# Plain 32-bit projections from a ring of 15 weight slots, and local scores that alternate between batches

### What does this kernel compute?

```python
# x: (16, 64, 512), ctx: (16, 64, 512); a core has 2 sequences = 128 rows
# 1 local attention, 8 heads, window of 16 along the feature axis
x = x + tanh(g_xattn[0]) * local_attention(layernorm(x), ctx, Wq, Wk, Wv, Wo)      # 64x64 weights
# 2 dense layer with LoRA
h = layernorm(x)
x = x + tanh(g_ffn[0]) * (h @ kernel + bias + lora_delta(h))                        # 512x512
# 3 grouped attention, 32 query heads, 8 key heads, head size 128
h = layernorm(x)
q = rope(h @ wq)      # 512x4096: pieces q0..q7 of 512 columns
k = rope(ctx @ wk)    # 512x1024: k0, k1
v = ctx @ wv          # 512x1024: v0, v1
o = softmax(q @ k.T / sqrt(128), masked) @ v
x = x + tanh(g_xattn[1]) * (o @ wo)                                                 # 4096x512: o0..o7
# 4 router over 4 experts of rank 16, the best 2 kept
h = layernorm(x)
x = x + tanh(g_ffn[1]) * top2_experts(h, router_w, A, B)
```

### Which lines change?

No piece is split. `wh`, `wl`, `cTh`, `cTl`, `xTh`, `xTl` and all instructions that write them are gone, and the room goes to a ring of 15 slots and to a `ctxT` of its own. The k, v and q projections are four plain 32-bit products each instead of twelve in the rounded type. `RING` also stands in three places whose text isn't touched: the first loop of loads (L335) now issues 15 pieces ahead of the mask, the second (L339) begins at piece 15, and `if n == RING + 4: load_experts()` (L341) now comes after piece 19 instead of piece 11. In the local attention the scores of both sequences of a half are made together, slot by slot in turn, and the second half's scores come before the first turning of probabilities.

```diff
-RING = 7
-
-SPLIT = [use for use in USES if use[0] in ("k", "v", "q")]
...
+RING = 15
+
...
-        wh, wl = al.sb("wh", [P, PARTS, KT, D], F32R), al.sb("wl", [P, PARTS, KT, D], F32R)
-        cTh, cTl = al.sb("cTh", [P, KT, P], F32R), al.sb("cTl", [P, KT, P], F32R)
+        ctxT = al.sb("ctxT", [P, KT, P])
...
                 if n >= RING:
                     before = USES[n - RING]
-                    if before in NTH:
-                        for half in range(2):
-                            sp.wait_ge(*low_made(before, half))
-                    else:
-                        sp.wait_ge(*used(before))
+                    sp.wait_ge(*used(before))
                 sp.dma_start(ring[:, n % RING], a["weights"][n]).then_inc(w_in[n], 16)
...
-            for half in range(2):
-                split_low(dve, half, "k", 1)
...
-                if half == 0:
-                    for part in range(2):
-                        split_low(dve, part, "q", 0)
...
-            def score0(c):
-                half, b = divmod(c, SEQS)
+            def score0(half):
+
                 pe.wait_ge(s["qx_act"], ACT_HEADS * (half + 1))
                 pe.wait_ge(s["qx_dve"], (HEADS0 - ACT_HEADS) * (half + 1))
                 if half:
-                    pe.wait_ge(s["lim0"], c - SEQS + 1)
-                rows = slice(b * SEQ, b * SEQ + SEQ)
+                    pe.wait_ge(s["lim0"], SEQS * half)
                 for slot in range(SLOTS):
-
                     n, width = half * SLOTS + block_of(slot), min(STREAM, (SLOTS - slot) * SPAN)
...
+                    for b in range(SEQS):
+                        rows = slice(b * SEQ, b * SEQ + SEQ)
+                        last = pe.matmul(s0_ps[b][:, slot * SPAN:slot * SPAN + width], qx[rows, n].rearrange("p h t -> p (h t)"),
+                                         kpad[rows, n * STRETCH:n * STRETCH + width], start=True, stop=True)
+                        if slot == SLOTS - 1:
+                            last.then_inc(s["score0"], 1)
...
+            def project_context(bank, use, done, steps):
+
+                w = piece(*use)
+                if steps[0] == 0:
+                    pe.wait_ge(w_in[PLACE[use]], 16)
+                    pe.wait_ge(s["ctxT_in"], 16)
+                for k in steps:
+                    last = pe.matmul(bank[:], ctxT[:, k], w[:, k], start=(k == 0), stop=(k == KT - 1))
+                if steps[-1] == KT - 1:
+                    last.then_inc(s[done], 1)
...
             pe.wait_ge(s["k0_ev"], HALVES)
-            for c in range(CHUNKS - 1):
-                score0(c)
+            score0(0)
             pe.wait_ge(s["v0_ev"], 1)
-            turn_values(0)
+            for half in range(HALVES):
+                turn_values(half)
+            score0(1)
             turn0(0)
-            score0(CHUNKS - 1)
-            turn_values(1)
             turn0(1)
...
-                project_split(q_ps[g % 2][:], xTh, xTl, ("q", g), (s["xlo"], 1) if g == 0 else None,
-                              ("hh", "lh", "hl") if g else ("hh", "hl", "lh")).then_inc(s["q1"], 1)
+                pe.wait_ge(w_in[PLACE["q", g]], 16)
+                w = piece("q", g)
+                for k in range(KT):
+                    last = pe.matmul(q_ps[g % 2][:], xT[:, k], w[:, k], start=(k == 0), stop=(k == KT - 1))
+                last.then_inc(s["q1"], 1)
```

More of the change, by code:

```diff
@@ L165, in flamingo_gated @@
         S0 = al.sb("S0", [P, CHUNKS, SLOTS, SPAN])
-        ctxT = S0[:, CHUNKS - 1].rearrange("p (k m) n -> p k (m n)", k=KT)
         smax0, ssum0, srec0 = (al.sb(n, [P, CHUNKS, SLOTS]) for n in ("smax0", "ssum0", "srec0"))
@@ L185, in flamingo_gated @@
         cap = al.sb("cap", [P, SEQS, SEQ])
-        xTh, xTl = al.sb("xTh", [P, KT, P], F32R), al.sb("xTl", [P, KT, P], F32R)
+        xT = al.sb("xT", [P, KT, P])
         qraw, qcos, qsin, qrot = (qx[:, n * 8:n * 8 + 8].rearrange("p (i m) h t -> p i m (h t)", i=2) for n in range(4))
@@ L226, in flamingo_gated @@
             "pt0", "pt0_ev", "pv0", "part", "out0", "x1",
-            "w_hi", "w_lo_dve", "w_lo_pool", "xlo",
             "a_sum", "b_sum", "aT", "aT_ev", "b_eff", "b_ev", "shared", "ones", "t1", "t1_ev", "axT", "axT_ev", "ffn", "x2",
-            "chi", "clo", "k1", "kraw", "kcos", "ksin", "krot", "kT", "kT_ev", "v1", "v1_ev",
+            "k1", "kraw", "kcos", "ksin", "krot", "kT", "kT_ev", "v1", "v1_ev",
             "t2", "t2_ev", "q1", "qraw", "qcos", "qsin", "qrot", "qT", "qT_ev", "capped",
@@ L238, in piece @@
             return ring[:, PLACE[use] % RING]
-        def parts(use):
-            return wh[:, NTH[use] % PARTS], wl[:, NTH[use] % PARTS]
         def used(use):
@@ L249, in used @@
             return s[name], value + 1
[L251 to L274, removed]
         def slots0(c):
@@ L371, in _ @@
             act.activation(vpad[:, PAD:PAD + D], v0_ps[:], ACT.Identity, bias=bias[:, 2:3]).then_inc(s["v0_ev"], 1)
-            act.wait_ge(s["ctxT_in"], 16)
-            act.activation(cTh[:], ctxT[:], ACT.Copy).then_inc(s["chi"], 1)
             def keep_values(half):
@@ L402, in _ @@
             exp0(0)
-            split_high(act, "k", 0)
             exp0(1)
@@ L406, in _ @@
             keep_turned0(0)
-            split_high(act, "k", 1)
             exp0(2)
@@ L411, in _ @@
             exp0(3)
-            split_high(act, "v", 0)
             keep_k(0)
@@ L420, in _ @@
                .then_inc(s["aT_ev"], 1)
-            split_high(act, "q", 0)
-            split_high(act, "q", 1)
             keep_k(1)
-            split_high(act, "v", 1)
             act.wait_ge(s["t1"], 1)
@@ L430, in _ @@
             keep_kT(0)
-            split_high(act, "q", 2)
             act.wait_ge(s["t2"], 1)
-            act.activation(xTh[:].rearrange("p k n -> p (k n)"), t2_ps[:], ACT.Copy).then_inc(s["t2_ev"], 1)
+            act.activation(xT[:].rearrange("p k n -> p (k n)"), t2_ps[:], ACT.Copy).then_inc(s["t2_ev"], 1)
             def keep_q(g):
@@ L470, in _ @@
             keep_q(0)
-            split_high(act, "q", 3)
             keep_q(1)
@@ L480, in _ @@
                     keep_q(g + 2)
-                if g + 4 < GROUPS:
-                    split_high(act, "q", g + 4, halves=(0,))
                 keep_o(g)
@@ L485, in _ @@
                     exp1(g + 1)
-                if g + 4 < GROUPS:
-                    split_high(act, "q", g + 4, halves=(1,))
                 if g + 2 < GROUPS:
@@ L536, in _ @@
             pool.tensor_copy(a_all[:, :, RANK:], a_shared[:]).then_inc(s["shared"], 1)
[L537 to L543, removed]
-            for half in range(2):
-                split_low(pool, half, "v", 0)
+            for c in range(CHUNKS - 1):
+                divide0(c)
             rotate_k(0)
-            for half in range(2):
-                split_low(pool, half, "q", 1)
             norms[1].root(pool)
@@ L551, in _ @@
             norms[2].root(pool)
-            for half in range(2):
-                split_low(pool, half, "q", 2)
             def sine(g):
@@ L577, in _ @@
                     divide1(g + 1)
-                if g + 4 < GROUPS:
-                    split_low(pool, 1, "q", g + 4)
             norms[3].root(pool)
@@ L671, in _ @@
                 norms[1].add_part(dve, half, x[:, cols])
-                if half == 0:
-                    for part in range(2):
-                        split_low(dve, part, "q", 0)
             norms[1].join_parts(dve)
             norms[1].apply(dve, xn[:], x[:])
-            for half in range(2):
-                split_low(dve, half, "v", 1)
             dve.wait_ge(s["moe_in"], 48)
@@ L691, in _ @@
             norms[2].apply(dve, xn[:], x[:])
-            dve.wait_ge(s["t2_ev"], 1)
-            dve.tensor_tensor(xTl[:].rearrange("p k n -> p (k n)"), t2_ps[:], xTh[:].rearrange("p k n -> p (k n)").bitcast(F32),
-                              ALU.subtract).then_inc(s["xlo"], 1)
             dve.wait_ge(s["averaged"], 1)
@@ L752, in _ @@
             total1(0)
-            for half in range(2):
-                split_low(dve, half, "q", 3)
             for g in range(GROUPS):
@@ L766, in _ @@
                 keep_o(g)
-                if g + 4 < GROUPS:
-                    split_low(dve, 0, "q", g + 4)
             dve.wait_ge(s["out1"], GROUPS - 1)
@@ L860, in score0 @@
                 if half:
-                    pe.wait_ge(s["lim0"], c - SEQS + 1)
-                rows = slice(b * SEQ, b * SEQ + SEQ)
+                    pe.wait_ge(s["lim0"], SEQS * half)
                 for slot in range(SLOTS):
                     n, width = half * SLOTS + block_of(slot), min(STREAM, (SLOTS - slot) * SPAN)
-                    last = pe.matmul(s0_ps[b][:, slot * SPAN:slot * SPAN + width], qx[rows, n].rearrange("p h t -> p (h t)"),
-                                     kpad[rows, n * STRETCH:n * STRETCH + width], start=True, stop=True)
-                last.then_inc(s["score0"], 1)
+                    for b in range(SEQS):
```

(34 more changed lines are left out.)

### What did one profiled run look like?

One profiled execution on the slowest core, in us unless ns is written; L12 is line 12 of the kernel. 1 busy time (PEld: TensorE's weight loads), 2 busy tenths in 40 slices (PEclk: granted clock), 3 DMA queues, 4 the chain that ended last, 5 costly groups with the idle time before them and its releaser, 6 DMA issues.

```text
span 158.9 us, 2328 instructions; the slowest of 8 cores (153.5 to 158.9 us)
## 1 busy us (share of the span) xinstructions
PE 136.8 (86%) x873; PEld 98.4 (62%) x873; DVE 100.7 (63%) x179; ACT 61.3 (39%) x106; POOL 75.0 (47%) x65
## 2 busy tenths in 40 slices
PE   7389995999866967984989898999999999999953
PEld 7277994996533645873767675575758484645731
DVE  0246999948997978446265997969191908422542
ACT  3149054528366061602174458254353223310110
POOL 5100507395999902949063469936666503110010
PEclk9999998555998799998799999999999999999975
DMA  3998999999407630009998080191857000000001
GB/s 86 236 281 273 342 330 334 318 320 332 202 2 276 258 74 0 2 12 301 311 353 342 4 264 0 31 417 82 313 214 260 8 0 0 0 2 4 0 0 66
DMA packets 6615, 26.43 MB, mean 166 GB/s; under 512 B 2283, under 2 KB 3051, under 8 KB 3660
## 3 DMA queue, kind: packets, MB, share of 16 engines
q1 hardware_dynamic: 6316, 25.79, 47.4%
q10 hardware_dynamic: 288, 0.49, 1.0%
HBM read 26.02 MB, written 0.26 MB: 165 GB/s over the span
## 4 chain that ended last, share of the span: by engine, by line
PE 49%; DVE 26%; DMA 7%; POOL 7%; issue 5%; SPq 2%; ACT 2%; DVEq 0%; POOLq 0%
PE products L1063 14%; PE products L913 12%; DMA eye_r<-in_eye_r 7%; DVE wl L273 7%; PE products L866 4%; PE products L1027 3%; POOL qx L561 2%; DVE kT L607 2%; PE products L1048 2%; PE products L985 2%; PE products L1071 2%; POOL wl L273 2%; DVE xn L140 2%; DVE kpad L663 2%; DVE S L651 2%
## 5 line engine op out<-in xcount | busy, mean ns | idle before, releaser
L273 POOL TENSOR_TENSOR wl<-ring,wh 128x1024 fp32r<-128x1024 f32 x12 | 33.7, 2819 | 0.8 <-ACT wh L259 0.8
L1063 PE MATMUL products<-ring,oT 128*128 128x512 f32 x56 | 26.2, 605 | 0.0
L259 ACT ACTIVATE wh<-ring 128x1024 fp32r<-128x1024 f32 x24 | 24.3, 1049 | 0.0
L273 DVE TENSOR_TENSOR wl<-ring,wh 128x1024 fp32r<-128x1024 f32 x12 | 23.5, 1981 | 0.0
L561 POOL TENSOR_TENSOR qx<-qx,tables 128x256 f32<-128x256 f32 x16 | 12.9, 827 | 16.3 <-ACT qx L441 16.3
L866 PEld LDWEIGHTS products<-kpad,qx 64*128 64x128 f32 x128 | 17.4, 223 | 1.6 <-ACT kpad L362 1.1
L866 PE MATMUL products<-kpad,qx 64*128 64x128 f32 (+3 forms) x128 | 17.7, 308 | 0.1
L1063 PEld LDWEIGHTS products<-ring,oT 128*128 128x128 f32 x56 | 9.9, 189 | 11.4 <-issue 11.4
L566 POOL TENSOR_TENSOR S<-S,srec 128x256 f32<-128x256 f32 x8 | 7.4, 926 | 15.5 <-DVE srec L739 15.5
L727 DVE TENSOR_TENSOR S<-products,cap 128x256 f32<-128x256 f32 x8 | 3.4, 424 | 15.9 <-PE products L1027 15.9
L136 POOL TENSOR_TENSOR norm_rstd<-norm_moments,norm_power 128x1 f32<-128x1 f32 x4 | 2.2, 554 | 22.6 <-DVE norm_moments L128 22.6
(11 more groups left out here) (142 smaller groups left out, 240.8 us busy)
## 6 DMA issues: line engine op xcount, KB each, us to landing
ring<-in_weights SPq DMA_DIRECT2D x23, 1024.0 KB, 10.7
small<-in_small ACTq DMA_DIRECT2D x1, 346.0 KB, 6.3
x<-in_x SPq DMA_DIRECT2D x1, 256.0 KB, 5.4
ctx_rows<-in_ctx SPq DMA_DIRECT2D x1, 256.0 KB, 7.1
S<-in_ctxT SPq DMA_DIRECT2D x1, 256.0 KB, 9.2
tables<-in_tables SPq DMA_DIRECT2D x1, 256.0 KB, 13.0
PT<-in_router_A SPq DMA_DIRECT2D x1, 136.0 KB, 2.4
ctx_rows<-in_B SPq DMA_DIRECT2D x1, 128.0 KB, 2.7
```

The source lines that it names most:

```text
L259: act.activation(parts(use)[0][:, steps], piece(*use)[:, steps], ACT.Copy).then_inc(s["w_hi"], 1)
L273: eng.tensor_tensor(low[:, steps], piece(*use)[:, steps], high[:, steps].bitcast(F32), ALU.subtract)\
L1063: last = pe.matmul(out1_ps[:], left[:, h], w[:, h], start=(g == 0 and h == 0), stop=(g == GROUPS - 2 and h == GH - 1))
```

### How fast was the old version?

| | |
|---|---|
| measured time, median of 3 (lowest, highest) | 161.08 us (159.74, 161.29) |
| the profiled execution: its own time, its span | 160.72 us, 158.9 us |
| TensorE matmul busy | 136.8 us (86%) |
| VectorE busy | 100.7 us (63%) |
| ScalarE busy | 61.3 us (39%) |
| GpSimd busy | 75.0 us (47%) |
| DMA | 26.43 MB, of it 23 weight pieces of 1024 KB |
| low parts: GpSimd | 12 x 2819 ns = 33.7 us |
| low parts: VectorE | 12 x 1981 ns = 23.5 us |
| high parts: ScalarE | 24 x 1049 ns = 24.3 us |
| router sum on VectorE (L681) | 0.63 us, from 64.17 us |

### Faster or slower?

Slower: a run takes 8.7% more time than it did.

The kernel took 174.43 us (median of 4, 173.81 to 175.84) beside 160.98 us before: a ratio of 1.087 with a 95% interval of 1.076 to 1.098, so 13.4 us or 8.7% slower.

What follows compares the result with a forecast made beforehand. It took VectorE in the local attention, the third norm's rows, then TensorE in the group loop as bounds. 161.1 + 4.6 (later norm) + 6.6 (dearer products) - 2 (shorter waits) = 170.3 us; predicted 170, range 163 to 175 us.

Steps and rivals of the forecast that it cites:

- strongest rival: Load queue: experts land by about 55 us after all, early 14 us kept, 5 us lost in groups, 152 us; chance 0.09.
- Early gain, all lost: Local attention and dense layer: low parts leave VectorE, dense layer done at about 55 us instead of 69, gain spent waiting.
- Landing of the experts: Load queue, landing in order: expert tensors behind 20 pieces and 1.7 MB of small loads land near 74.4 us.
- From landing to the q stage: Third norm: router sum, additions with statistics, root and norm need about 3.8 us, ending at 78.2 us instead of 73.6.
- Dearer products, less shorter waits: Group loop: four plain products 3.63 us against twelve rounded 2.80, 6.6 us more over eight pieces, less some 2 us of waits.
- an unchanged end: End of the kernel: claimed unchanged, adding nothing to the sum.
- the first term: Third norm's end: 4.6 us later than before, at 78.2 us instead of 73.6.
- the second: Group loop: 6.6 us more for eight pieces of q, less 2 us of shorter waits.
- order in the queue: Load queue: it lands in order, so experts queued behind piece 19 wait for everything ahead, until near 74.4 us.

### Why the prediction had the direction and the cause, and was 4.4 us low

The main cause of the slowdown is the wait for the experts' three small loads, 272 KB in all. With the longer ring they stand behind 20 pieces of weights instead of 12, land at 80.0 us, and VectorE waits for them before it adds the dense layer's result to x. With those loads alone put back behind piece 11, the kernel took 155.6 us instead of 174.4, and was 4% faster than the kernel before (ratio 0.961, 0.948 to 0.973). Without that wait the change is a gain. The prediction had named this as its strongest rival, experts landed by 55 us and a time of 152 us, at a chance of 9%: landed at 56.5 us, they gave 155.6 us.

**Early gain, all lost: right, though a third smaller than said.** The prediction had the dense layer done at 55 us instead of 69; it was 60.0 us. VectorE's low parts did leave the chain, but TensorE stood idle for 5.0 us (17.8 to 22.8 us) waiting for the first half's limits, and then worked at a mean granted clock of 0.69 between 20 and 30 us: the second half's 32 score products (64 records) took 5.38 us where the first half's had taken 3.76. It changed nothing in the time, since the whole gain went into the wait for the experts.

**Landing of the experts: the mechanism right, the step mis-sized.** The sum had them landed at 74.4 us, from 22.7 MB ahead of them at 329 GB/s. The bytes kept to that: 17 slices of the rate add up to 22.7 MB at 73.1 us. But the last expert load landed at 80.0 us, 5.6 us later than the sum. Between 76 and 80 us the DMA engines were only 27% busy. The packets that the trace kept show who was late: of the 512 packets of `router_A`, 480 had begun by 75.9 us, and the last 32, the share of one of the 16 engines, began only at 78.4 to 78.9 us; of the 128 of `first`, 120 had begun by 76.3 us and the last 8 at 79.3 to 79.4 us. So one engine ran some 3 us behind the others. Counting bytes gives the time of the mean engine, and the wait ends with the last. What held that engine back was not measured.

**From landing to the q stage: 6.1 us instead of some 5.** The router sum, both additions, the root and the norm took 4.05 us (80.04 to 84.09), against 3.8 in the sum. The transposes behind them took 1.97 us instead of 1.41, at half clock after 18 us of idle. With the 5.6 us above, the q stage began 11.0 us later than before, where the prediction had 4.6. This term was mis-sized most, and nearly all of it in the landing.

**Dearer products, less shorter waits: 2.1 us instead of 4.6.** The prediction took 2.80 us for twelve rounded products and 3.63 for four plain ones, 6.6 us more over eight pieces of q, less 2 us of waits, and an unchanged end. In the group loop a piece took 3.44 us, and the loop's period grew by 0.63 us, from 8.57 to 9.20: 2.5 us over q4 to q7, so 5.0 us over all eight, and the price was 1.6 us too high. Of the 2.5 us of q0 to q3, the shorter waits on VectorE and GpSimd paid for all but 0.6 us, about the 2 us said. The end of the kernel was 1.0 us shorter, as its last two products ran at a granted clock of 1.00 and took 1.13 us, where before they ran at 0.50 and took 2.07. The two errors, 6.4 us too low in the first term and 2.5 us too high in the second, leave 3.9 us of span; that they partly cancel is luck.

**That the wait is dear because of where it stands: shown apart.** With the loads as late as in the changed kernel, but the router's sum moved behind the work on q0 and q1, the kernel took 165.0 us: 9.4 us back without touching a load.

**That order in the queue is the whole reason: not so.** The prediction argued from a queue that lands in order, which is how the three loads came late in the changed kernel. But with the three loads on an empty queue of their own the last still took 17 to 22 us beside the streaming weights, and the kernel took 165.4 us in the fastest of four runs and 168.35 in their median; with the own queue and only three pieces in flight the last load took 14 to 18 us and the kernel 165.45 us. In these kernels late landing came with a stream without a pause, in whichever queue the small load was. Put back behind piece 11 the three loads found a gap, since SyncE waits there for the local attention before it issues them, and the last landed in 3.8 to 7.7 us. With 7 slots, where the stream has gaps, it landed in 5 to 7 us and the kernel took 154.6 us in the fastest run and 157.67 in the median of four.

### What carries over to other kernels?

When a ring of buffers is lengthened, look at every load that is placed by a count of ring slots, and at every small load behind the stream: work out its landing from the bytes ahead of it, add some microseconds for the last engine (here 3), and ask which wait it ends. Put small operands ahead of the bulk or into a gap of it, and place the wait for them as late in the engine's order as their first real use; a second queue doesn't free them from a stream that fills the DMA engines. A deeper ring pays only where a weight is waited for; here 7 slots (154.6 us in the fastest run, 157.67 in the median) did about as well as 15 with the three loads put back (155.6 us).

### What did the runs show of the hardware that I had not expected?

- The last of three small loads on an otherwise empty DMA queue took 17.0 to 22.0 us while another queue streamed weights at over 300 GB/s, and 3.8 to 7.7 us (over the eight cores) when the loads were issued into a gap of the stream.
- SyncE itself was held up behind the stream: issuing the loads of `router_A` and `B` took it 3.58 and 6.62 us in the changed kernel, 0.38 and 0.51 us before, and 0.38 and 0.55 us with the loads put into the gap behind piece 11.
- Two score products with 64 rows each, on the two halves of the partitions, ran side by side: 64 records took 3.76 us alternating, where 96 took 10.82 us one sequence after the other, so 32 took 3.6; the granted clock was 1.00 in both. The Trainium skill, page "TensorE: Matmul & The Clock Gate", section "Part 3: Packing small matmuls — row/col tiling", says that small matmuls at different tile positions run concurrently in the same array, and that a weight load overlaps matmuls in flight only when its row group differs; these rows agree.
- Idleness cost TensorE its clock. In windows of 4 us of the changed kernel (TensorE busy, its weight loads, VectorE, ScalarE, GpSimd, then the granted clock, DMA share and GB/s) it fell to 0.50, which is 1.2 of 2.4 GHz, while TensorE did nothing, and was back at 1.00 only after it had worked from 84 to 88 us:

```profile
60.00:64.00 4.00, 2.55 (x6) 0.76 (x5) 0.00 (x0) 0.00 (x0) 0.00 (x0) 1.00 0.99 362
64.00:68.00 4.00, 0.00 (x0) 0.00 (x0) 0.00 (x0) 0.00 (x0) 0.00 (x0) 0.90 1.01 326
68.00:72.00 4.00, 0.00 (x0) 0.00 (x0) 0.00 (x0) 0.00 (x0) 0.00 (x0) 0.50 0.95 320
...
76.00:80.00 4.00, 0.00 (x0) 0.00 (x0) 0.00 (x0) 0.00 (x0) 0.00 (x0) 0.50 0.27 106
...
84.00:88.00 4.00, 3.87 (x11) 2.60 (x12) 0.79 (x4) 1.58 (x3) 0.00 (x0) 0.54 0.00 0
88.00:92.00 4.00, 4.00 (x10) 1.71 (x9) 0.81 (x1) 0.60 (x1) 0.82 (x2) 1.00 0.08 12
```

- VectorE and GpSimd slowed each other. The same VectorE norm of 128x512 took 2.48 us before, while GpSimd made a low part, and 0.55 us in the changed kernel, where GpSimd stood idle. The same GpSimd rotation of k (128x512) took 2.11 us before, at 63.3 us, while VectorE worked without a pause to 64.8 us, and 1.27 us in the changed kernel, at 54.3 us, where VectorE stood idle.
